# Last batch of a decoder layer: the second and third norm's factors by ScalarE's Ln and Exp, both halves normalised by VectorE, y's sums and the mix in another order

**Profiler page.** One profiled execution on the slowest core, in us unless ns is written; L12 is line 12 of the kernel. 1 busy time (PEld: TensorE's weight loads), 2 busy tenths in 40 slices (PEclk: granted clock), 3 DMA queues, 4 the chain that ended last, 5 costly groups with the idle time before them and its releaser, 6 DMA issues.

```text
span 332.0 us, 5589 instructions
## 1 busy us (share of the span) xinstructions
PE 301.9 (91%) x2018; PEld 256.3 (77%) x2018; DVE 266.2 (80%) x336; ACT 223.6 (67%) x587; POOL 72.6 (22%) x99
## 2 busy tenths in 40 slices
PE   3997778999979979999999899999999899889991
PEld 2756557788868969999898789898989798777461
DVE  0593999978698999986849999959669999986823
ACT  2598966977956777686756997675856887821520
POOL 1177051111111331311110532210104412121411
PEclk9999999999999979999999999999999999999998
DMA  7999006685536123938280436474731538336000
GB/s 223 344 306 330 34 4 199 138 201 122 142 70 182 62 69 64 231 64 210 52 205 4 129 63 156 99 172 115 186 71 63 128 67 219 65 71 120 1 32 32
DMA packets 17723, 41.86 MB, mean 126 GB/s; under 512 B 3224, under 2 KB 8864, under 8 KB 17696
## 3 DMA queue, kind: packets, MB, share of 16 engines
q1 hardware_dynamic: 13664, 26.82, 25.0%
q0 software_dynamic: 4032, 14.68, 24.6%
HBM read 25.64 MB, written 1.18 MB: 81 GB/s over the span
## 4 chain that ended last, share of the span: by engine, by line
PE 49%; DVE 9%; ACT 5%; POOL 4%; issue 3%; POOLq 0%; DVEq 0%; ACTq 0%
PE proj_ps L430 11%; PE o_ps L410 6%; PE s_ps L386 4%; PE pt_ps L398 3%; PE s_ps L374 3%; PE w_ps L311 3%; PE w_ps L309 3%; PE w_ps L310 3%; PE o_ps L411 3%; PE s_ps L417 2%; DVE wqkv_f L929 2%; DVE wqkv_f L921 2%; PE t_ps L496 2%; PE t_ps L478 2%; ACT L730 1%
## 5 line engine op out<-in xcount | busy, mean ns | idle before, releaser
L929 DVE TENSOR_TENSOR_SCAN wqkv_f<-wqkv_f 128x1024 f32<-128x1024 f32 x32 | 72.5, 2265 | 0.3
L430 PE MATMUL proj_ps<-wp_f,o_sb 128*128 128x256 f32 x256 | 60.8, 380 | 1.2 <-DVE o_sb L909 1.2
L1201 POOL DMA_DIRECT2D y_sb<-wqkv_f x28 | 24.6, 878 | 170.4 <-DVE wqkv_f L938 124.2
L695 ACT ACTIVATE wqkv_f<-dt,a_mat 128x255 f32<-128x255 f32 x128 | 54.1, 501 | 5.7 <-DVE wqkv_f L1099 2.9
L430 PEld LDWEIGHTS proj_ps<-wp_f,o_sb 128*128 128x128 f32 x256 | 46.2, 190 | 6.8 <-DVE o_sb L909 1.7
L660 ACT ACTIVATE e_sb<-s_ps,negmax 128x128 f32<-128x128 f32 x64 | 22.7, 366 | 31.9 <-DVE negmax L898 31.9
L410 PE MATMUL o_ps<-pt_sb,kv_sb 128*128 128x256 f32 x128 | 38.9, 386 | 4.7 <-ACT pt_sb L674 4.7
L309 PE MATMUL w_ps<-xT_hi,wqkv_hi 128*128 128x256 f16 x150 | 41.0, 273 | 0.4 <-ACT q_sb L643 0.3
L311 PE MATMUL w_ps<-xT_hi,wqkv_lo 128*128 128x256 f16 x150 | 40.9, 273 | 0.0
L310 PE MATMUL w_ps<-xT_lo,wqkv_hi 128*128 128x256 f16 x150 | 40.9, 273 | 0.0
L909 DVE TENSOR_TENSOR o_sb<-o_ps,rz_sb 128x512 f32<-128x512 f32 x32 | 22.1, 689 | 22.9 <-PE o_ps L411 22.6
(11 more groups left out here) (173 smaller groups left out, 559.8 us busy)
## 6 DMA issues: line engine op xcount, KB each, us to landing
y_sb<-wqkv_f POOLq DMA_DIRECT2D x28, 512.0 KB, 6.0
b_row<-bc_rows SPq DMA_DIRECT2D x16, 512.0 KB, 5.8
c_row<-bc_rows SPq DMA_DIRECT2D x16, 512.0 KB, 4.2
wp_f<-in_wpT SPq DMA_DIRECT2D x1, 2048.0 KB, 13.6
wqkv_f<-in_wqkvT SPq DMA_DIRECT2D x1, 1536.0 KB, 7.8
resid<-in_x SPq DMA_DIRECT2D x1, 1024.0 KB, 5.4
wqkv_f<-in_wqkvT SPq DMA_DIRECT2D x1, 768.0 KB, 7.7
xT_f<-in_xT SPq DMA_DIRECT2D x1, 768.0 KB, 15.0
```

Of the source, the lines that this page charges most:

```text
L430: m = pe.matmul(proj_ps[:, a * HID:(a + 1) * HID], o_sb[:, h, a * P:(a + 1) * P], wp_f[:, g * QPG + h, :], start=g == h == a == 0, stop=g ...
L695: e = act.activation(decay[:, t % 2, at + 1:at + S], dt[:, j, b * S + 1:(b + 1) * S], ACT.Exp, scale=a_mat[:, j, 2 * m + n:2 * m + n + 1])
L929: dve.tensor_tensor_scan(h_st[:, t % 2, :], decay[:, t % 2, :], drive[:, t % 2, :], 0.0, ALU.mult, ALU.add).then_inc(scan_done, 1)
```

**Starting point.**

| what | value |
|---|---|
| device time, median of 3 | 333.82 us (333.52 to 337.4) |
| the profiled execution: its own time, its span | 333.83 us, 332.0 us |
| mean granted TensorE clock | 0.991 |
| busy share: PE, DVE, ACT, POOL | 91%, 80%, 67%, 22% |
| chain that ended last: PE, DVE, ACT, POOL | 49%, 9%, 5%, 4% |
| silu of the last batch's norm 1 on ScalarE (L854) | two in 1.09 us from 310.89 |
| mix of batch 2 (L1016), its `bn_stats` (L959), its `bn_aggr` (L962) | 0.88 us from 310.43, 0.75 us from 311.41, 0.25 us from 312.20 |
| gate multiply of batch 3 on VectorE (L954) | 0.66 us from 312.36 |
| activation table load behind it on ScalarE (L859) | 1.28 us from 312.98 |
| store of batch 2 (L275), median from issue to landing | 2.1 us, issued at 315.56 |

**Computes.**

```python
# x (4, 256, 256), ctx (4, 256, 128); S = 256 tokens a batch, float32
def _layernorm(x, axis=-1, eps=1e-05):
    m = jnp.mean(x, axis=axis, keepdims=True)
    v = jnp.var(x, axis=axis, keepdims=True)
    return (x - m) / jnp.sqrt(v + eps)
...
x = _layernorm(x + attention(x, weight_qkv, weight_proj))   # 16 heads, 4 KV heads, causal
x = _layernorm(x + selective_scan(ctx, x, ...))             # 16 states; the result is multiplied by silu(x)
x = _layernorm(x + ffn(x, W_up, W_down, W_gate, W_expert))
# ffn: relu(x W_up^T) W_down^T + (sum of the two routing weights) * (x W_expert)
#      the routing weights are the softmax of the two largest of 8 gate logits
```

**Change tried.** In the last batch, `norm_scale` on GpSimd is replaced for norms 2 and 3 by two ScalarE activations, Ln of variance plus EPS and Exp of -0.5 times that. VectorE normalises both halves. The table loaded is the set that holds both functions. In VectorE's order, batch 2's routing weights and mix go ahead of `fold` (y's sums) of batch 3, and batch 2's moments behind the gate multiply; ScalarE's norm of batch 2 goes from ahead of norm 2 to behind the last routing exponential. A column `eps` is added, with one more memset at the start.

```diff
@@ -135,6 +135,7 @@
         rstd = sb("rstd", [P, 3, 2 * B])
         negm = sb("negm", [P, 3, 2 * B])
         mhalf = sb("mhalf", [P, 2])
+        eps = sb("eps", [P, 1])
         shift = sb("shift", [P, 3, 2 * B])
         top = sb("top", [P, 2 * B, 8])
         top_d = sb("top_d", [P, 2 * B, 2])
@@ -216,6 +217,7 @@
         top_done, top_d_done, route_exp, route = sem("top_done"), sem("top_d_done"), sem("route_exp"), sem("route")
         last_full = {n: sem(f"last_{n}_full") for n in ("gT", "x2T0", "x2T1", "up0", "up1", "logits", "expert", "down")}
         last_fold, last_res2, last_x2T, last_hidden = sem("last_fold"), sem("last_res2"), sem("last_x2T"), sem("last_hidden")
+        last_rstd = [sem(f"last_rstd{n}") for n in range(3)]
         last_top, last_mix = sem("last_top"), sem("last_mix")
         last_y = [sem(f"last_y{a}") for a in range(2)]
         expert_mixed, y_ready = sem("expert_mixed"), sem("y_ready")
@@ -856,20 +858,24 @@
             for t in (2 * LB, 2 * LB + 1):
                 act.activation(resid[:, t, :], resid[:, t, :], ACT.Identity, bias=shift[:, 0, t:t + 1],
                                scale=rstd[:, 0, t:t + 1]).then_inc(x1_ready, 1)
-            act.preload_act_table(ACT.Exp)
-            last_norm(LB - 1)
-            act.wait_ge(shift_done[1], B)
-            act.activation(res2[:, 0, :], res2[:, 0, :], ACT.Identity, bias=shift[:, 1, 2 * LB:2 * LB + 1],
-                           scale=rstd[:, 1, 2 * LB:2 * LB + 1]).then_inc(x2_ready, 1)
+            act.preload_act_table_set("natural_log_exp_and_others")
+
+            def last_scale(n):
+                act.wait_ge(mv_done[n], 2 * B)
+                act.activation(veps[:, n, two], mv[:, n, two, 1], ACT.Ln, bias=eps[:]).then_inc(last_rstd[n], 1)
+                act.wait_ge(last_rstd[n], 1)
+                act.activation(rstd[:, n, two], veps[:, n, two], ACT.Exp, scale=-0.5).then_inc(last_rstd[n], 1)
+
+            act.wait_ge(consts, 3)
+            last_scale(1)
             act.wait_ge(last_full["x2T0"], 1)
             act.activation(x2T[:, 0, :], last_ps["x2T"][0][:, 0:S], ACT.Copy).then_inc(last_x2T, 1)
             act.wait_ge(last_full["up0"], 1)
             act.activation(hidden[:, 0, :], last_ps["up"][0][:, 0:S], ACT.Relu).then_inc(last_hidden, 1)
             act.wait_ge(top_d_done, B)
             act.activation(top_e[:, two, :], top_d[:, two, :], ACT.Exp).then_inc(route_exp, 1)
-            act.wait_ge(shift_done[2], B)
-            act.activation(res3[:, 2 * LB, :], res3[:, 2 * LB, :], ACT.Identity, bias=shift[:, 2, 2 * LB:2 * LB + 1],
-                           scale=rstd[:, 2, 2 * LB:2 * LB + 1]).then_inc(last_y[0], 1)
+            last_norm(LB - 1)
+            last_scale(2)
 
         @block.vector
         def _(dve):
@@ -1016,6 +1022,8 @@
                     m = dve.scalar_tensor_tensor(out=res3[:, t, :], in0=t_ps[:, a * HID:(a + 1) * HID],
                                                  scalar=rw_sum[:, t, :], in1=res3[:, t, :], op0=ALU.mult, op1=ALU.add)
                     m.then_inc(t_free if a else expert_mixed, 1)
+
+            def expert_moments(b):
                 dve.wait_ge(expert_mixed, b + 1)
                 dve.wait_ge(t_free, t_unit(b, "expert") + 1)
                 moments(res3[:, 2 * b:2 * b + 2, :], 2, b)
@@ -1036,6 +1044,7 @@
                     elif ph == "expert":
                         routing_weights(b)
                         mix_expert(b)
+                        expert_moments(b)
 
             def series(c, op):
                 e = sp_e[c]
@@ -1130,19 +1139,22 @@
             two = slice(2 * LB, 2 * B)
             flat = res2.rearrange("p a n -> p (a n)")
             add_projection(LB)
-            fold(LB)
             routing_weights(LB - 1)
             mix_expert(LB - 1)
+            fold(LB)
             gate(LB)
+            expert_moments(LB - 1)
             dve.wait_ge(last_full["gT"], 1)
             dve.wait_ge(x1_ready, 2 * B)
             dve.wait_ge(t_free, t_unit(LB - 1, "down") + 1)
             dve.tensor_tensor(flat, w_ps, resid[:, two, :].rearrange("p a n -> p (a n)"), ALU.add).then_inc(last_res2, 1)
             dve.wait_ge(last_res2, 1)
             moments(res2, 1, LB)
-            dve.wait_ge(shift_done[1], B)
-            dve.tensor_scalar(res2[:, 1, :], res2[:, 1, :], mv[:, 1, 2 * LB + 1, 0:1], rstd[:, 1, 2 * LB + 1:2 * LB + 2],
-                              ALU.subtract, ALU.mult).then_inc(x2_ready, 1)
+            dve.wait_ge(last_rstd[1], 2)
+            for a in range(2):
+                t = 2 * LB + a
+                dve.tensor_scalar(res2[:, a, :], res2[:, a, :], mv[:, 1, t, 0:1], rstd[:, 1, t:t + 1], ALU.subtract,
+                                  ALU.mult).then_inc(x2_ready, 1)
             dve.wait_ge(last_full["x2T1"], 1)
             dve.tensor_copy(x2T[:, 1, :], last_ps["x2T"][1][:, 0:S]).then_inc(last_x2T, 1)
             dve.wait_ge(last_full["up1"], 1)
@@ -1168,21 +1180,24 @@
             dve.tensor_tensor(r, t_ps, r, ALU.add).then_inc(last_mix, 1)
             dve.wait_ge(last_mix, 3)
             moments(res3[:, two, :], 2, LB)
-            dve.wait_ge(shift_done[2], B)
-            dve.tensor_scalar(res3[:, 2 * LB + 1, :], res3[:, 2 * LB + 1, :], mv[:, 2, 2 * LB + 1, 0:1],
-                              rstd[:, 2, 2 * LB + 1:2 * LB + 2], ALU.subtract, ALU.mult).then_inc(last_y[1], 1)
+            dve.wait_ge(last_rstd[2], 2)
+            for a in range(2):
+                t = 2 * LB + a
+                dve.tensor_scalar(res3[:, t, :], res3[:, t, :], mv[:, 2, t, 0:1], rstd[:, 2, t:t + 1], ALU.subtract,
+                                  ALU.mult).then_inc(last_y[a], 1)
 
         @block.gpsimd
         def _(pool):
             pool.memset(mask_f[:], 0.0).then_inc(consts, 1)
             pool.memset(mhalf[:], -0.5)
+            pool.memset(eps[:], EPS).then_inc(consts, 1)
             pool.memset(ident[:], 0.0).then_inc(consts, 1)
-            pool.wait_ge(consts, 2)
+            pool.wait_ge(consts, 3)
             pool.affine_select(out=ident[:], in_=ident[:], compare_op=ALU.not_equal, fill=1.0, base=0, pattern=[[-1, P]],
                                channel_multiplier=1).then_inc(consts, 1)
             pool.affine_select(out=mask_f[:], in_=mask_f[:], compare_op=ALU.is_ge, fill=MASKED, base=0, pattern=[[-1, P]],
                                channel_multiplier=1).then_inc(consts, 1)
-            pool.wait_ge(consts, 4)
+            pool.wait_ge(consts, 5)
             pool.tensor_copy(ident_b[:], ident[:]).then_inc(consts_b, 1)
             pool.tensor_copy(mask_b[:], mask_f[:]).then_inc(consts_b, 1)
 
@@ -1247,8 +1262,6 @@
                 phases(tail_at(POOL_TAIL, s, "b"))
             norm_scale(0, LB)
             norm_scale(2, LB - 1)
-            norm_scale(1, LB)
-            norm_scale(2, LB)
 
 
 # ---- launch: one core; the inputs are transposed here, the output is as the reference has it ----
```

**After the run.** The kernel now needs 0.79% less time.

| | before | changed |
|---|---|---|
| device time, median of 20 runs | 335.71 us | 332.96 us |
| the profiled execution: own time, span | 333.83 us, 332.0 us | 334.08 us, 332.3 us |
| mean granted TensorE clock in it | 0.991 | 0.986 |

The ratio of the times (changed over before) is 0.9921, with a 95% interval of 0.9892 to 0.9951: the kernel is faster by 0.79%, 2.65 us of 335.71, and by 1.6 to 3.6 us with the interval. The interval of the ratio leaves out 1. The median of before is 335.71 here and was 333.82 in the three runs shown further up.

What follows compares the result with a forecast made beforehand. Where the change acts, the prediction took a chain of small pieces in the last batch, not throughput, as the bound. 1.3 us (third norm) plus 0.55 us (second) gave 1.85 us off 333.82 us: 331.95 us, range 331.1 to 333.0.

Steps and rivals of the forecast that it cites:

- Third norm: Last batch, behind the third moments: Ln and Exp 0.20 us each, VectorE halves 0.41 us each; second store issued 1.3 us earlier.
- Second norm: Last batch: 0.2 us from sooner normalised halves plus 0.35 to 0.47 us from an earlier gate multiply; counted as 0.55 us.
- That the idle products would be the next limit: Second norm on TensorE: beyond 0.2 us, gain needs the 18 idle products, which stand behind the gT transposes, to start earlier.
- The order of VectorE: Batch 2 moments moved behind the gate multiply, which can start at 311.98 or earlier, not 312.36; gives 0.35 to 0.47 us.
- The rival, table loads between Ln and Exp: ScalarE: up to four loads at 1.28 us each, less the gain, about 337.1 us; no separate chance given.
- The absolute time: Whole kernel: device time predicted at 331.95 us, with a range of 331.1 to 333.0 us.
- the change stays within 2%: Whole kernel: chance 0.97 of staying within 2%, against 0.01 for faster and 0.02 for slower by over 2%.

**Where the prediction held, and where it failed: the second norm and the level of the time.**

The change makes the kernel faster because it shortens the two norms of the last batch, which lie on the chain that sets the end. In the profiles the stretch from the add of the last batch's projection to the end of the span shrank from 25.40 to 23.19 us, by 2.21 us: 1.17 us behind the third norm's moments and 1.04 us in the second norm. The measured ratio of 0.9921 (0.9892 to 0.9951) is a gain of 2.65 us, 1.6 to 3.6 with its interval, and 2.21 us lies within it. The prediction had 1.85 us.

- **Third norm, forecast 1.3 us.** Its reason was that four GpSimd operations and a half on ScalarE, 2.24 us from the end of the moments to the last half, give way to Ln, Exp and two halves on VectorE. This held: the first store is issued 1.23 us sooner behind the moments, and the end of the span comes 1.17 us sooner. Of the terms, Exp took the 0.20 us it was given; Ln took 0.29 to 0.30 us, not 0.20. This is the larger part of the gain, and in the profile it came with the new factors alone: with VectorE's old order the first store was issued just as soon behind the moments.
- **Second norm, forecast 0.55 us, measured 1.04 us.** This is the step that failed. The prediction took the idle time of two matmul rows for all that TensorE could gain: 0.22 us ahead of the `x2T` transposes, which wait for the normalised halves, and 0.47 us ahead of the `gT` transposes, which wait for the gate multiply. Both are short. With the new factors alone, 18 idle products ended last ahead of `x2T`, and the ScalarE copy of `x2T` came 0.43 us sooner, not 0.22 at most. With the new order alone, 20 idle products ended last ahead of `gT`, and the 18 products behind them started 0.69 us sooner, not 0.47 at most. The changed kernel got 0.43 us of the first and 0.61 us of the second, where the sum had about 0.2 and 0.35. The matmul rows end too late: where the transposes follow the products without a wait, the row of the products (315.47 us and 4.05 long) ends 0.16 us after the row of the transposes has begun (319.36). The weight-load rows of the same transposes err the other way. They showed 0.71 and 0.97 us.
- **That the idle products would be the next limit** was right, only later than thought, and it holds for both sets. In the changed kernel the `x2T` transposes follow the 18 products with no wait, 0.23 us after the halves are ready. With 14 products for 18 the copy came 0.51 us sooner than in the changed kernel's profile, and 0.42 us sooner than in a kernel whose 18 products start at the same time (the changed kernel, with VectorE's sums made to wait for GpSimd's shift); with 22 for 18, in a kernel that was otherwise the same, it came 0.87 us later. The 20 products ahead of `gT` left 0.08 us: nothing done to the gate multiply made the 18 start earlier than 6.28 us from the add, against 6.36 in the changed kernel. Fewer than 20 were not run.
- **The order of VectorE** was forecast to bring 0.35 to 0.47 us at the gate multiply. In the changed kernel's profile it brought 0.64 us (5.76 to 5.12 us from the add), and in the three kernels where no GpSimd operation of that norm was slowed by a sum, 0.94 us, of which the 20 products let 0.69 us through. The forecast saw that the moments of batch 2 no longer stand in front of the gate multiply. It didn't see that with the sums moved back, two of GpSimd's four operations ahead of the silu take 0.19 us each, where beside the sums they had taken 0.53 and 0.72. In the changed kernel's profile the fourth operation met a sum instead and took 0.76 us for 0.20, so that the silu came 0.29 us sooner and not 0.87.
- **The move of ScalarE's norm of batch 2** wasn't priced at all. With it put back ahead of Ln, ScalarE is busy with batch 2 when the second moments are ready, Ln starts 0.65 us later, and the end comes 0.27 us later than in the changed kernel's profile, or 0.40 us later than in the kernel whose sums wait for the shift, where the 18 products start at the same time.
- **The rival, table loads between Ln and Exp**, didn't occur: Exp starts 0.03 to 0.04 us behind Ln in both norms. The Trainium skill says as much, in "ScalarE: Activation LUTs", section "🔬 Table sets: the hidden batching unit": one set holds both, and Ln followed by Exp costs one load. The trace agrees.
- **The absolute time** came inside its range by luck. 331.95 us was forecast from 333.82 us, the median of three runs of the kernel before, less 1.85; the changed kernel took 332.96 us. Beside it the kernel before took 335.71 us. So the level was 1.9 us too low and the gain 0.8 us too small, and the two offset each other in part. Against the 333.82 us the prediction started from, the measured time is lower by only 0.86 us. The forecast that the change stays within 2% held.

What stays open: the difference between the 2.21 us of the profiles and the 2.65 us of the times isn't explained and need not exist, since the interval holds both. How much of the gain belongs to each part rests on one profile of each kernel. The timed ratios of the parts were too wide to tell: 0.9997 (0.9952 to 1.0043) for the new factors alone and 0.9979 (0.9941 to 1.0017) for the new order alone. The first even leaves out, narrowly, the 0.5% that its profile shows.

**What to carry to other kernels.**

Where a chain of small pieces sets the end, don't take the slack of a TensorE instruction from one row. In this case the idle time of its matmul row was too small (0.22 and 0.47 us) and that of its weight-load row too large (0.71 and 0.97), and what could be gained lay between (0.43 and 0.69). When the pieces of a chain get shorter, idle products that were sized to fill its gaps become the chain: size them again. Here four fewer were worth about 0.4 us, and the stretch behind them took the same 8.59 us. And in reordering one engine, look at what the moved work was running beside: with two sums moved away from a neighbour's small operations, the silu started up to 0.87 us sooner, which the forecast for the new position had not counted.

**What the runs showed of the hardware.**

- **GpSimd beside VectorE.** A GpSimd operation on 128x2 elements that takes 0.19 us alone took 0.53, 0.72 and 0.76 us when it met a VectorE sum with both inputs in SBUF, and in each case its row ended 0.05 us behind that of the sum. Power took 0.71 us beside the mix, whose one large input comes from PSUM, and 0.70 us with nothing beside it. The Trainium skill, "SBUF — State Buffer", section "Who interferes with whom", says that a VectorE instruction with two SBUF inputs contends with a GpSimd instruction that reads SBUF, and that issue order decides which of the two blocks. The trace agrees on which operations meet, and on the order in two of the three cases, where the slowed operation starts 0.18 and 0.02 us behind the sum. The third, the slowed shift of the changed kernel, has its start recorded 0.03 us ahead of the sum, which the rule doesn't account for.
- **A difference of a few hundredths of a microsecond.** With the shift recorded 0.03 to 0.04 us ahead of the sum, it took 0.76 us in one profile and 0.19 us in three others, and the gate multiply came 0.3 us later in the one. What decides between the two isn't shown. When VectorE's sums were made to wait for the shift, it took 0.19 us and the copy of `x2T` came only 0.09 us sooner than in the one.
- **Small activations.** Ln with a bias column took 0.28 to 0.30 us, Exp on the same 128x2 without one 0.20 us. A table load took 1.28 us in every profile here, and behind the one at 117.50 us in the kernel before the next activation starts at 118.79, with no further wait. The Trainium skill, "ScalarE: Activation LUTs", section "🎯 Rules for kernel authors", has about 0.3 us for an activation with such a bias and about 2.7 us for a switch of table set. The trace agrees on the first; on the second the measured 1.28 us decides.
- **The spread between runs.** The same changed kernel took 330.67 us at a granted clock of 0.996, the highest, and 334.33 and 335.01 us at 0.981, the lowest; the longest of its runs, 335.84 us, was at 0.986, so the clock isn't all of it. A change of 2 us in the last 25 us of such a kernel is read from its profile with an anchor near the end: ten timed runs of each part could not resolve it.
